# The sum over states y += h C in the middle stage: both halves in one GpSimd instruction, none on VectorE

**Profile.** One profiled execution on the slowest core, in us unless ns is written; L12 is line 12 of the kernel. 1 busy time (PEld: TensorE's weight loads), 2 busy tenths in 40 slices (PEclk: granted clock), 3 DMA queues, 4 the chain that ended last, 5 costly groups with the idle time before them and its releaser, 6 DMA issues.

```text
span 457.4 us, 3800 instructions; the slowest of 8 cores (452.2 to 457.4 us)
## 1 busy us (share of the span) xinstructions
PE 341.4 (75%) x1131; PEld 190.2 (42%) x1131; DVE 373.5 (82%) x551; ACT 217.4 (48%) x402; POOL 140.6 (31%) x116
## 2 busy tenths in 40 slices
PE   0885999959979869769897798442578376776776
PEld 0654666636547445435454343121232122332324
DVE  2496355875066687998999999998987999999997
ACT  1364767736528679555656656120065322222220
POOL 2035111774203014464132132523409222222221
PEclk9997999988989989997999998875599699889889
DMA  8800000000000000714233173310046632334200
GB/s 215 284 1 3 23 0 1 0 0 2 0 1 2 0 0 13 173 36 70 86 89 82 60 103 82 92 46 0 0 98 163 161 115 92 92 92 94 46 1 23
DMA packets 14660, 27.87 MB, mean 61 GB/s; under 512 B 1824, under 2 KB 3168, under 8 KB 14256
## 3 DMA queue, kind: packets, MB, share of 16 engines
q1 hardware_dynamic: 13584, 26.96, 23.0%
q10 hardware_dynamic: 1056, 0.67, 0.5%
HBM read 26.94 MB, written 0.69 MB: 60 GB/s over the span
## 4 chain that ended last, share of the span: by engine, by line
DVE 56%; PE 27%; issue 8%; ACT 5%; DMA 2%; POOL 1%; DVEq 0%; SPq 0%; ACTq 0%
DVE hst L1678 17%; DVE hst L1689 7%; PE bank L1119 7%; PE bank L1042 4%; DVE dBx L1685 4%; DVE m_g L1635 3%; PE bank L1034 3%; PE bank L1036 2%; PE bank L1035 2%; DVE xs L1670 2%; DVE neg_max L1488 2%; DMA VO<-in_attn_o 2%; PE bank L1081 2%; DVE m_s L1649 1%; DVE hst L1542 1%
## 5 line engine op out<-in xcount | busy, mean ns | idle before, releaser
L665 POOL TENSOR_TENSOR xs<-xs,hst 128x512 f32<-128x512 f32 x32 | 41.7, 1302 | 158.5 <-DVE hst L1689 158.5
L1678 DVE TENSOR_TENSOR_SCAN hst<-dA,dBx 128x1024 f32<-128x1024 f32 x32 | 80.1, 2503 | 0.0
L1119 PE MATMUL bank<-PT,VO 128*128 128x512 f32 x128 | 67.3, 616 | 2.6 <-ACT PT L765 2.6
L1488 DVE TENSOR_REDUCE neg_max<-bank 128x1 f32<-128x512 f32 x64 | 43.7, 684 | 24.6 <-PE bank L1036 23.9
L813 ACT ACTIVATE Pb<-bank,neg_max 128x512 f32<-128x512 f32 x64 | 44.1, 690 | 32.9 <-DVE neg_max L1488 32.6
L1042 PE MATMUL bank<-ident,Pb 128*128 128x128 f32 x256 | 41.1, 286 | 17.4 <-DVE GT_lo L1454 16.8
L653 POOL TENSOR_TENSOR Pb<-Pb,rsum 128x512 f32<-128x512 f32 x22 | 25.8, 1173 | 86.9 <-DVE rsum L1493 86.8
L1034 PE MATMUL bank<-xnT_hi,GT_hi 128*128 128x512 f32 x64 | 45.5, 711 | 4.2 <-ACT Pb L813 2.6
L1042 PEld LDWEIGHTS bank<-ident,Pb 128*128 128x128 f32 x256 | 33.3, 149 | 35.5 <-issue 29.1
L896 ACT ACTIVATE dA<-delta,A_c 128x1022 f32<-128x1022 f32 x32 | 36.5, 1141 | 22.1 <-DVE hst L1678 16.5
L765 ACT ACTIVATE PT<-bank 128x512 f32<-128x512 f32 x64 | 38.0, 595 | 10.1 <-PE bank L1042 9.8
(11 more groups left out here) (232 smaller groups left out, 690.3 us busy)
## 6 DMA issues: line engine op xcount, KB each, us to landing
BCs<-rows SPq DMA_DIRECT2D x26, 512.0 KB, 4.8
Pb<-rows SPq DMA_DIRECT2D x6, 512.0 KB, 4.9
wB<-rows SPq DMA_DIRECT2D x8, 256.0 KB, 3.5
PT<-rows SPq DMA_DIRECT2D x8, 256.0 KB, 5.8
W1T<-in_W SPq DMA_DIRECT2D x1, 1024.0 KB, 10.7
W2T<-in_W SPq DMA_DIRECT2D x1, 1024.0 KB, 13.4
W3T<-in_W SPq DMA_DIRECT2D x1, 1024.0 KB, 15.5
VO<-in_attn_q SPq DMA_DIRECT2D x1, 576.0 KB, 6.4
```

The costliest lines, as they stand in the source:

```text
L665: pool.tensor_tensor(y[:, 1, :], y[:, 1, :], hst[:, k % 2, 1, :], ALU.add).then_inc(y_added.sem, 1)
L1119: ins = pe.matmul(YA[:], VO[:, m, h * P:(h + 1) * P], PT[:, h % 2, m, :], start=(h == 0 and m == 0), stop=(h == NH - 1 and m == NT - 1))
L1488: dve.tensor_reduce(neg_max[:, s % 4:s % 4 + 1], lg_bank(f"s{s}", a)[:], AX.X, ALU.max, negate=True).then_inc(max_ready.sem, 1)
L1678: dve.tensor_tensor_scan(flat(hst[:, k % 2]), flat(dA[:, k % 2]), flat(dBx[:, k % 2]), 0.0, ALU.mult, ALU.add).then_inc(scan_done.sem, 1)
```

**Old kernel.**

| | before |
|---|---|
| median of 3 runs | 460.12 us (459.15 to 668.68) |
| the profiled execution's own time | 459.17 us |
| its span on the slowest core | 457.4 us (cores 452.2 to 457.4) |
| VectorE (DVE) busy | 373.5 us, 82% of the span |
| TensorE (PE) busy | 341.4 us, 75% |
| ScalarE (ACT) busy | 217.4 us, 48% |
| GpSimd (POOL) busy | 140.6 us, 31% |
| chain that ended last, share of DVE | 56% |
| chain that ended last, share of PE | 27% |

**Computes.**

```python
x  = x + attn(xn) + fp4_ffn(xn)                      # layer 0
xn = layernorm(x)
x  = x + ssm(xn) + experts(xn)                       # layer 1

# in ssm: 256 channels (two halves of 128), 16 states n, 512 tokens t
dA  = exp(delta[..., None] * A)
dBx = delta[..., None] * Bm[:, :, None, :] * xs[..., None]
h_t = dA_t * h_(t-1) + dBx_t
y_t = sum_n h_t[:, n] * C_t[n]                       # 16 products with C, added up
y   = (y + xs * D) * silu(z)
out = y @ out_w + residual
```

**Modification.** GpSimd's add takes both halves in the middle stage (128 x 1024 in place of 128 x 512) and keeps half 1 alone in the last stage. VectorE's add and the entry `s2_17` that held the last of them are gone. `y_summed`, which counted VectorE's adds in the middle stage and TensorE's in the last, counts only the latter.

```diff
-TAIL = (..., "s2_16", "zn", "gates", "g_copy", "s2_17", "b_epi0", ...
+TAIL = (..., "s2_16", "zn", "gates", "g_copy", "b_epi0", ...
...
-        REST = {"s2_16": ("s2_before", NS), "s2_17": ("s2_before", NS + 1)}
+        REST = {"s2_16": ("s2_before", NS)}
...
-        y_summed = Sem("y_summed", NS)
+        y_summed = plain("y_summed")
...
-                pool.tensor_tensor(y[:, 1, :], y[:, 1, :], hst[:, k % 2, 1, :], ALU.add).then_inc(y_added.sem, 1)
+                m = 1 if b == LAST else 0
+                pool.tensor_tensor(y[:, m:NHALF], y[:, m:NHALF], hst[:, k % 2, m:NHALF], ALU.add).then_inc(y_added.sem, 1)
...
             def gate_y(b):
                 pool.wait_ge(y_added.sem, y_added.now(b, NS))
-                pool.wait_ge(y_summed.sem, y_summed.now(b, NS))
...
                     if b:
                         act.wait_ge(y_added.sem, y_added.before(b))
-                        act.wait_ge(y_summed.sem, y_summed.before(b))
...
             def s2(n, b):
-                if n >= 2 and b < LAST:
-
-                    k = n - 2
-                    dve.wait_ge(hC_ready.sem, hC_ready.now(b, k + 1))
-                    if k:
-                        dve.wait_ge(y_summed.sem, y_summed.now(b, k))
-                    else:
-                        dve.wait_ge(skip_ready.sem, skip_ready.now(b, 1))
-                    dve.tensor_tensor(y[:, 0, :], y[:, 0, :], hst[:, k % 2, 0, :], ALU.add).then_inc(y_summed.sem, 1)
                 if 1 <= n <= NS:
                     k = n - 1
...
                     if k >= 2:
                         dve.wait_ge(y_added.sem, y_added.now(b, k - 1))
-                        dve.wait_ge(y_summed.sem, y_summed.now(b, k - 1))
+                        if b == LAST:
+                            dve.wait_ge(y_summed, k - 1)
```

More of the change, by code:

```diff
@@ L72 @@
 DIRECT = 2
-TAIL = ("w2", "w1", "w1", "xn2T", "s2_16", "zn", "gates", "g_copy", "s2_17", "b_epi0", "si", "znT",
+TAIL = ("w2", "w1", "w1", "xn2T", "s2_16", "zn", "gates", "g_copy", "b_epi0", "si", "znT",
         "si", "g_first", "b_epi1", "xmT", "xi", "mg", "g_second", "gexp", "xpad", "w1", "sres", "weights", "w_rows", "taps_1",
@@ L1268, in y_half0 @@
                 pe.wait_ge(hC_ready.sem, hC_ready.now(b, k + 1))
-                pe.matmul(Y_tail[:], ident[:], hst[:, k % 2, 0, :], start=False, stop=(k == NS - 1)).then_inc(y_summed.sem, 1)
+                pe.matmul(Y_tail[:], ident[:], hst[:, k % 2, 0, :], start=False, stop=(k == NS - 1)).then_inc(y_summed, 1)
             def b_out_half(c, b):
@@ L1707, in b_gate @@
             def b_gate(b):
-                dve.wait_ge(y_summed.sem, y_summed.now(b, NS))
+                dve.wait_ge(y_summed, NS)
                 dve.tensor_tensor(yz[:, 0, :], Y_tail[:], sz[:, 0, :], ALU.mult).then_inc(yz_ready.sem, 1)
```

**After the run.** The kernel now needs 0.62% more time.

| | before | after |
|---|---|---|
| median, us | 459.32 (458.09 to 668.68, 6 runs) | 462.44 (461.14 to 475.07, 6 runs) |
| ratio | | 1.0062, 95% interval 1.004 to 1.0084 |
| span of the slowest core, us | 457.4 | 460.7 |
| VectorE busy, us | 373.5 | 375.8 |
| VectorE instructions | 551 | 535 |

The account below looks back on a forecast made before the run. The prediction took VectorE to bound the middle stage. States gaining 3.6 us and losing 4.4 us, with an even tail, gave about +0.8 us on 460.1: 461.0 us, between 456.5 and 466.

Parts of the forecast that it names:

- the tail stays about even: End of the middle stage: GpSimd's gate follows the last add, starting near 325.0 instead of 325.4 us; no term in the sum.
- That VectorE and GpSimd take turns where VectorE reads two SBUF operands: Middle stage: the two do not run together with both operands in SBUF; VectorE's add takes 1.35 us instead of 0.68.
- The removal's worth: Middle stage: 16 VectorE adds, about 0.6 us net each, leave the path, some 10 us of VectorE.
- The sum over the states: Middle stage's 16 states: some 6 gain, -3.6 us, and some 9 lose 0.5 us each, +4.4 us; about +0.8 us.
- The strongest way to slower: Middle stage: all states lose 0.5 us or more, 468 to 470 us; slower by over 2% had chance 0.06.

**Why the prediction was right on the states and wrong on the tail.**

**The time lay in the range.** Forecast were 461.0 us between 456.5 and 466, within 2% of the kernel before; measured were 462.44 us, 1.0062 (1.004 to 1.0084) of it. The forecast rise was 0.9 us on 460.1, the measured one is 2.9 us. The range was wide enough to hold a term that the sum did not have, so that the time lay in it does not speak for the working of the tail.

**The main cause of the measured slowdown is the tail of the middle stage.** With VectorE's late add went the wait that kept GpSimd's gate behind `m_th`, the four small instructions that normalise the last batch's input. GpSimd's add, gate and residual add (2.38 + 2.34 + 1.26 us) each got in ahead of one of the four, `m_th` grew from 2.06 to 6.25 us, and the stretch from the last state to the first product of the last batch from 42.24 to 44.63 us, mean of the cores. Of these, 2.3 us lie before the first step of the convolution, which came 12.89 us behind the last state's product before and 15.19 us after. With only the last state's add changed, the kernel took 461.49 us, 1.0053 (1.0035 to 1.0071); with all but the last state's add changed, 459.45 us, 0.9998 (0.9982 to 1.0014); with the whole change and the gate made to wait for `m_th`, 460.16 us, 1.0017 (1.0005 to 1.003), a stretch of 42.88 us and a convolution that began after 13.21 us.

**The step that failed** is the one by which the tail stays about even, as the gate starts near 325.0 us instead of 325.4. The start was right: 3.76 us behind the product in place of 4.05. What was not asked is what VectorE has in hand at that moment. Before, it was reading PSUM; after, the longer add had left two of the four pieces of `m_th` still to do, and the gate needed no one's leave. Nor did the forecast look for contention there: it counted VectorE instructions with two SBUF operands, and these read one SBUF tensor. Yet one of the four had taken 1.29 us beside GpSimd's add before, against 0.34 us alone. The measured size of this term is +2.4 us in place of 0.

**That VectorE and GpSimd take turns where VectorE reads two SBUF operands** held in the rows read: with GpSimd in the way, a scan takes 4.05 us in place of 2.28, `dBx` 3.31 in place of 1.20. The Trainium skill, "SBUF — State Buffer", "Who interferes with whom", says that the port pair shared by the two is held for a whole instruction and that the other blocks fully; these rows agree. By the same section `tensor_scalar` can be in this contention too, while `tensor_reduce` on trn2 never is. The trace agrees with both: a piece of `m_th`, a `tensor_scalar` with one SBUF tensor and two scalars for each partition, takes 0.34 us alone and up to 2.50 us beside GpSimd, while a `TENSOR_REDUCE` on SBUF took 0.17 us at 326.36 us, in the midst of the gate (325.39 to 327.74 us, the kernel before).

**The removal's worth**, forecast as 0.6 us for each add, held nearly, with 0.55 us measured: with half 0 left out and nothing in its place, the 15 intervals between states fell by 8.2 us and the kernel to 449.97 us, 0.9789 (0.9757 to 0.9822).

**The sum over the states**, about +0.8 us from 3.6 us won and 4.4 us lost (nine losses of 0.5 us are 4.5 us), held against +0.91 us measured, from 3.2 us won and 4.1 us lost, but not piece by piece. Six intervals between states did win, four of them the forecast 0.6 us. One of the others won only 0.10 us, and is the one that differed by 1.2 us between the cores. The last one won 0.71 us though no attention work covered its add, because GpSimd's multiply for the experts slid into the next interval, which lost 1.54 us. The other eight lost 0.17 to 0.49 us, where the forecast had 0.5 us for each. That one large loss made up for eight small ones was luck.

**The strongest way to slower**, 468 to 470 us from a loss in every state, did not come about: the reads of PSUM do cover GpSimd's longer add where they are long enough (2.35 us of add, a scan of 2.28 us behind it).

With the gate held back, the longer last add costs 0.3 us: the convolution then begins 13.21 us behind the last product, against 12.89 us before, on every core. What stays open is how much of the states' 0.9 us reaches the kernel's time. It is clear in the timelines of all cores (118.5 against 117.6 us), while with the first 15 states alone changed the time was no different from before (0.9998, at most 1.0014), and the mean span of the cores rose by 0.4 us.

**What to carry to other kernels.**

In this kernel, moving adds from VectorE to GpSimd won time in the main where VectorE was reading PSUM while GpSimd worked, and lost it elsewhere. Taking them off VectorE was worth 8.2 us, and doing them on GpSimd cost 9.1 us, mostly as longer VectorE instructions, since the same 128x512 add takes 0.68 us on VectorE and 1.27 us on GpSimd. Before a wait is removed together with the work that it was for, look what it kept apart: here it kept two GpSimd instructions, the gate and the residual add, out of a row of small VectorE instructions, and its loss cost more than all the rest of the change. Look for such contention in the duration of instructions, since it did not show as idle time here, and price a small change by the interval between like instructions on all cores, where 0.1 us can be seen.

**What the runs showed of the hardware that was not expected.**

- VectorE and GpSimd, where they contend, took turns instruction by instruction. A row of four 0.34 us VectorE instructions let three GpSimd instructions in front, 6.25 us in all, while the single scan behind a GpSimd add waited for one. It would follow that a contended VectorE instruction waits more often when it is split; no run here split or joined one.
- A small VectorE instruction waits as a large one does: an operation on 128x32 elements took 1.22 us beside GpSimd and 0.19 us alone.
- GpSimd waits as well: its power function on 128x4 elements took 2.96 us beside the scan (319.00 us, core 7, after) and 1.40 us in the kernel before, where VectorE's add stood ahead of the scan. It cost nothing, as the next VectorE instruction that needed it came after.
